# Moving sums of squares to ScalarE and step widths to GpSimd in a selective-scan stage

## The edit

VectorE's reduction over `sq` is dropped; ScalarE makes the squares head by head and writes their sums with its accumulator (12 short instructions in place of two). The last step of softplus, max(z, 0) + ln(1 + exp(-|z|)), was one VectorE instruction at k = 4; now ScalarE clips z in place (`Relu`) and GpSimd adds, after its multiply of k = 4. The key tables (`k_cos`, `k_sin`) are made by GpSimd after k = 5 instead of VectorE at k = 3. The product of step width and input, `du`, is made for two chunks of 128 channels in one instruction a quarter, ahead of the scan of k = 7, instead of one chunk at a time at k = 2 and k = 6.

```diff
@@ -90,7 +90,7 @@
 
         psum = ctx.enter_context(nc.psum_tensor("scan_psum", [P, 8, 512], F32))
         decay = [psum[:, 2 * i:2 * i + 2, :].rearrange("p b t -> p (b t)") for i in range(2)]
-        du = [psum[:, 4, SUB * i:SUB * i + SUB] for i in range(2)]
+        du = psum[:, 4, 0:2 * SUB].rearrange("p (c t) -> p c t", c=2)
         y = [psum[:, 5 + i, :] for i in range(2)]
         pro = psum[:, 7, :]
 
@@ -207,8 +207,8 @@
         act_u, act_dr, act_sp = sem("act_u"), sem("act_dr"), sem("act_sp")
         act_exp, act_y, act_kv, act_q = sem("act_exp"), sem("act_y"), sem("act_kv"), sem("act_q")
         dve_du, dve_dbu, dve_h = sem("dve_du"), sem("dve_dbu"), sem("dve_h")
-        act_z, dve_dl = sem("act_z"), sem("dve_dl")
-        dve_ss, act_rs = sem("dve_ss"), sem("act_rs")
+        act_z, pool_dl = sem("act_z"), sem("pool_dl")
+        act_rs, pool_kt = sem("act_rs"), sem("pool_kt")
         pool_nt, pool_rs, pool_qr = sem("pool_nt"), sem("pool_rs"), sem("pool_qr")
         pool_hc, pool_k = sem("pool_hc"), sem("pool_k")
         sp_mark, pool_mark = sem("sp_mark"), sem("pool_mark")
@@ -383,9 +383,27 @@
                 wait(pool, st_q[p], stored)
                 pool.tensor_tensor(qg[p][:, D:QW], n_r2[:, G:G + H], n_r0[:, G:G + H], ALU.mult).then_inc(pool_qr, 1)
 
+            def step(t, h, q):
+
+                g = 4 * t + q + 4
+                pool.wait_ge(act_sp, 3 * (g + 1))
+                wait(pool, act_exp, 32 * t)
+                wait(pool, dve_du, 4 * t)
+                pool.tensor_tensor(delta[1 - h][:, :, GRP * q:GRP * q + GRP], zg[:], sp_a[:], ALU.add
+                                   ).then_inc(pool_dl, 1)
+
+            def key_tables(g):
+                wait(pool, pool_k, 5 * g)
+                for out, table, i in ((k_cos, cos, 0), (k_sin, sin, 1)):
+                    pool.tensor_tensor(
+                        out[:].rearrange("p (a f) -> p a f", a=2),
+                        table[:, bass.ds(g * HALF, HALF)].unsqueeze(1).to_broadcast([P, 2, HALF]),
+                        one_ks[:, i, :].rearrange("p (a f) -> p a f", a=2), ALU.mult).then_inc(pool_kt, 1)
+
             def keys(g, p):
 
                 k = 5 * g
+                pool.wait_ge(pool_kt, 2 * (g + 1))
                 pool.wait_ge(pool_rs, g + 1)
                 pool.tensor_tensor(k_n[:], k_raw[:], k_rs[:].unsqueeze(2).to_broadcast([P, G, HD]),
                                    ALU.mult).then_inc(pool_k, 1)
@@ -415,6 +433,12 @@
                                            ALU.mult).then_inc(pool_hc, 1)
                     if k == 1 and parts.gather:
                         weights(s + 6, q % 2)
+                    if k == 4 and parts.second:
+                        step(t, h, q)
+                    if k == 5 and parts.fourth:
+                        if isinstance(t, int) and s == 3:
+                            pool.wait_ge(rope_ok, 1)
+                        key_tables(s - 3)
                     if k == 6 and parts.fourth:
                         rms(s - 3, (q + 1) % 2, 16 * half(t, q - 3))
                         keys(s - 3, (q + 1) % 2)
@@ -449,7 +473,7 @@
 
                     c, j, e = 2 * (q % 2) + k // 4, k % 4, 8 * s + k
                     if q % 2 == 0 and k == 0:
-                        act.wait_ge(dve_dl, 4 * t + 2 * (q // 2) + 2)
+                        act.wait_ge(pool_dl, 4 * t + 2 * (q // 2) + 2)
                     wait(act, dve_h, e - 1)
                     at = SUB * (q // 2)
                     for i in range(4):
@@ -472,9 +496,8 @@
                 def take_u():
                     g = s + 5
                     act.wait_ge(pe_u, g + 1)
-                    free = 8 * t + 4 * (q // 3)
-                    wait(act, dve_du, free)
-                    wait(act, pe_res, free)
+                    wait(act, dve_du, 4 * t + 2 * (q // 3))
+                    wait(act, pe_res, 8 * t + 4 * (q // 3))
                     k = (q + 1) % 4
                     nc.scalar.copy(u[h if q == 3 else 1 - h][:, :, GRP * k:GRP * k + GRP],
                                    pro.rearrange("p (c t) -> p c t", c=NCH)).then_inc(act_u, 1)
@@ -489,7 +512,7 @@
                 def add_bias():
                     g = s + 5
                     act.wait_ge(pe_z, g + 1)
-                    wait(act, dve_dl, g)
+                    wait(act, pool_dl, g)
                     for c in range(NCH):
                         za = nc.scalar.activation(zg[:, c, :], pro[:, GRP * c:GRP * c + GRP], ACT.Identity,
                                                   bias=dt_bias[:, c:c + 1])
@@ -502,6 +525,7 @@
                     nc.scalar.activation(sp_a[:], zg[:], ACT.Abs).then_inc(act_sp, 1)
                     act.wait_ge(act_sp, 3 * g + 1)
                     nc.scalar.activation(sp_a[:], sp_a[:], ACT.Exp, scale=-1.0).then_inc(act_sp, 1)
+                    nc.scalar.activation(zg[:], zg[:], ACT.Relu)
 
                 def softplus_ln():
                     g = s + 4
@@ -512,10 +536,12 @@
                     g, p = s - 2, q % 2
                     act.wait_ge(pe_q, g + 1)
                     wait(act, st_q[p], 16 * half(t, q - 2))
-                    wait(act, dve_ss, g)
+                    wait(act, act_rs, 3 * g)
                     nc.scalar.copy(qg[p][:, 0:D], pro)
-                    nc.scalar.activation(sq[:, G:G + H, :].rearrange("p h d -> p (h d)"), pro, ACT.Square
-                                         ).then_inc(act_q, 1)
+                    for i in range(H):
+                        sum_sq = nc.scalar.activation(sq[:, G + i, :], pro[:, HD * i:HD * i + HD], ACT.Square,
+                                                      accum_out=n_ss[:, G + i:G + i + 1])
+                    sum_sq.then_inc(act_q, 1)
 
                 def take_kv():
                     g, p = s - 3, (q + 1) % 2
@@ -524,13 +550,16 @@
                     wait(act, pool_k, 5 * g)
                     nc.scalar.copy(kvg[p][:, G * HD:KV], pro[:, G * HD:KV])
                     nc.scalar.copy(k_raw[:].rearrange("p g d -> p (g d)"), pro[:, 0:G * HD])
-                    nc.scalar.activation(sq[:, 0:G, :].rearrange("p g d -> p (g d)"), pro[:, 0:G * HD], ACT.Square
-                                         ).then_inc(act_kv, 1)
+                    for i in range(G):
+                        sum_sq = nc.scalar.activation(sq[:, i, :], pro[:, HD * i:HD * i + HD], ACT.Square,
+                                                      accum_out=n_ss[:, i:i + 1])
+                    sum_sq.then_inc(act_kv, 1)
 
                 def key_rms():
 
                     g = s - 3
-                    act.wait_ge(dve_ss, g + 1)
+                    act.wait_ge(act_q, g + 1)
+                    act.wait_ge(act_kv, g + 1)
                     wait(act, pool_qr, g)
                     nc.scalar.activation(n_mh[:], n_ss[:], ACT.Identity, scale=-0.5 / HD, bias=eps_half[:]
                                          ).then_inc(act_rs, 1)
@@ -738,67 +767,36 @@
                 dve.wait_ge(c_neg, 1)
                 nc.vector.tensor_scalar(neg_a[:], neg_a[:], -1.0, None, ALU.mult).then_inc(zero_ok, 1)
                 dve.wait_ge(c_a, 2)
-                nc.vector.memset(n_ss[:], 0.0).then_inc(rope_ok, 1)
+                dve.sem_inc(rope_ok, 1)
 
             def times_b(t, h, q, k):
 
                 c, j, e = 2 * (q % 2) + k // 4, k % 4, 8 * (4 * t + q) + k
                 if q % 2 == 0 and k in (0, 2):
                     dve.wait_ge(ld_bc[q // 2][k // 2], 16 * (t + 1))
-                if j == 0:
-                    dve.wait_ge(dve_du, 8 * t + 4 * (q // 2) + c + 1)
+                if k == 0:
+                    dve.wait_ge(dve_du, 4 * t + q + 1)
                 wait(dve, dve_h, e + 1 - RING)
-                nc.vector.tensor_tensor(dbu[:, k % RING, :, :], du[c % 2].unsqueeze(1).to_broadcast([P, 4, SUB]),
+                nc.vector.tensor_tensor(dbu[:, k % RING, :, :], du[:, c % 2, :].unsqueeze(1).to_broadcast([P, 4, SUB]),
                                         bc[q // 2][:, 4 * j:4 * j + 4, 0, :], ALU.mult).then_inc(dve_dbu, 1)
 
-            def prepare(t, h, b, c):
-
-                n = 8 * t + 4 * b + c
-                if c == 0:
-                    dve.wait_ge(dve_dl, 4 * t + 2 * b + 2)
-                wait(dve, dve_dbu, 4 * (n - 1))
-                at = SUB * b
-                nc.vector.tensor_tensor(du[c % 2], delta[h][:, c, at:at + SUB], u[h][:, c, at:at + SUB], ALU.mult
+            def prepare(t, h, q):
+
+                if q % 2 == 0:
+                    dve.wait_ge(pool_dl, 4 * t + q + 2)
+                wait(dve, dve_dbu, 8 * (4 * t + q))
+                at, c = SUB * (q // 2), 2 * (q % 2)
+                nc.vector.tensor_tensor(du, delta[h][:, c:c + 2, at:at + SUB], u[h][:, c:c + 2, at:at + SUB], ALU.mult
                                         ).then_inc(dve_du, 1)
 
             def quarter(t, h, q, parts):
                 s = 4 * t + q
-
-                def softplus():
```

(34 more changed lines are left out.)

## The program it belongs to

```python
u = einsum('bct,bcd->bdt', x, weights[conditions])            # conditioned input
x_dbl = einsum('bld,ed->ble', u, x_proj_w)                    # delta_r (128), B (16), C (16)
delta = softplus(einsum('blr,dr->bld', delta_r, dt_proj_w) + dt_proj_b)
A = -exp(A_log)
h = exp(delta * A) * h + (delta * u) * B_t                    # per token, channel and 16 states
y = sum over states of h * C_t, + u * D
x = x + y

q, k, v = x @ Wq.T, x @ Wk.T, x @ Wv.T
k = k * rsqrt(mean(k * k) + EPS) * (1 + k_norm_scale)         # q in the same way, 8 + 4 heads of 64
k = concat([k1 * cos - k2 * sin, k2 * cos + k1 * sin])        # rotary positions
...                                                           # paged attention, routed feed-forward
```

## The kernel as it stood

| what | value |
|---|---|
| time, median of 3 | 2246.5 us |
| the profiled execution, its time | 2239.75 us |
| its span | 2238.0 us |
| busy in the span | TensorE 88%, VectorE 65%, ScalarE 50%, GpSimd 53% |
| busy from 250 to 400 us (150 us of the scan stage) | TensorE 135.51, VectorE 150.00, ScalarE 101.08, GpSimd 120.89 us |
| granted TensorE clock, 250 to 400 us | 0.99 of full speed |
| idle before a GpSimd multiply, 100 to 1000 us, waiting for the scan | 160.9 us |
| reading an accumulator of ScalarE (attention stage) | 187 ns each, 0.10 us until the next one starts |

### Profiler output for the unedited kernel

How to read it: one execution, slowest core, us unless ns; L and a number is a source line. 1 busy time by engine, 2 the same in 40 slices (tenths; PEclk the granted TensorE clock), 3 DMA queues, 4 the chain that set the end, 5 groups by cost and what they waited for, 6 DMA issues and landing times. The chain is left out here.

```text
span 2238.0 us, 32225 instructions
## 1 busy us (share of the span) xinstructions
PE 1963.4 (88%) x9152; PEld 1265.0 (57%) x9152; DVE 1465.2 (65%) x2569; ACT 1111.3 (50%) x2953; POOL 1192.4 (53%) x1162
## 2 busy tenths in 40 slices
PE   5789988998998899887399889899897999999998
PEld 4666766666676666554255555555565444444444
DVE  6799999999999999995367667666675000000101
ACT  3666666666666666553266666666564101001010
POOL 1477788888778887775677777666650000000000
PEclk8899999999999999999599999999999999999999
DMA  4321333332233332211774444434430021110202
GB/s 151 148 106 68 120 125 125 115 122 94 112 120 125 124 124 106 92 53 43 232 234 133 127 132 132 115 111 122 112 94 21 20 68 31 49 51 28 80 0 69
DMA packets 138504, 225.70 MB, mean 101 GB/s; under 512 B 40611, under 2 KB 95910, under 8 KB 132962
## 3 DMA queue, kind: packets, MB, share of 16 engines
q1 hardware_dynamic: 105266, 161.93, 21.0%
q0 software_dynamic: 31744, 61.07, 9.9%
q10 hardware_dynamic: 1328, 0.91, 0.1%
HBM read 211.44 MB, written 40.51 MB: 113 GB/s over the span
## 5 line engine op out<-in xcount | busy, mean ns | idle before, releaser
L414 POOL TENSOR_TENSOR hid<-hid,bc 128x1024 f32<-128x1024 f32 x256 | 620.3, 2433 | 193.3 <-DVE hid L807 192.7
L935 PE MATMUL scan_psum<-hid,ident 128*128 128x256 f32 x2048 | 541.5, 395 | 107.9 <-POOL hid L414 107.9
L807 DVE TENSOR_TENSOR_SCAN hid<-scan_psum,dbu 128x1024 f32<-128x1024 f32 x256 | 581.8, 2273 | 3.9 <-ACT scan_psum L457 3.9
L935 PEld LDWEIGHTS scan_psum<-hid,ident 128*128 128x128 f32 x2048 | 384.3, 195 | 286.6 <-POOL hid L414 143.7
L457 ACT ACTIVATE scan_psum<-delta,neg_a 128x252 f32<-128x252 f32 x1024 | 423.8, 465 | 122.3 <-DVE hid L807 120.2
L751 DVE TENSOR_TENSOR dbu<-scan_psum,bc 128x1024 f32<-128x1024 f32 x256 | 307.2, 1200 | 0.1
L900 PE MATMUL scan_psum<-w_qkv,x 128*128 128x512 f32 x512 | 260.8, 595 | 3.9 <-ACT sq L517 2.4
L1615 PE MATMUL ffn_psum<-xs_in,w 128*128 128x512 f32 x512 | 227.5, 607 | 9.2 <-DMA xs_in<-xs_scratch 9.2
L1130 POOL DMA_INDIRECT kv<-in_kv_rows,old_now x192 | 187.7, 978 | 87.9 <-POOL new_now L1126 48.6
L1578 ACT ACTIVATE ffn_hid<-ffn_psum,b 128x512 f32<-128x512 f32 x64 | 44.0, 687 | 379.1 <-PE ffn_psum L1615 379.1
L1138 POOL DMA_INDIRECT kv<-kv_scratch,new_now x192 | 198.5, 1034 | 61.7 <-issue 57.0
(11 more groups left out here) (171 smaller groups left out, 2489.8 us busy)
## 6 DMA issues: line engine op xcount, KB each, us to landing
bc<-bc_scratch SPq DMA_DIRECT2D x32, 2048.0 KB, 7.4
q_scratch<-qg SPq DMA_DIRECT2D x32, 260.0 KB, 2.1
q_in<-q_scratch SPq DMA_DIRECT2D x32, 260.0 KB
x_pair<-in_x_pairs SPq DMA_DIRECT2D x32, 256.0 KB, 2.8
xt<-in_x_tp SPq DMA_DIRECT2D x16, 512.0 KB, 8.6
x_scratch<-x SPq DMA_DIRECT2D x16, 512.0 KB, 2.9
kv_scratch<-kvg SPq DMA_DIRECT2D x32, 256.0 KB, 2.0
w<-in_w SPq DMA_DIRECT2D x8, 1024.0 KB, 8.5
```

Source lines behind the costliest of these rows:

```text
L414: pool.tensor_tensor(hid[:, r, :, :], hid[:, r, :, :], bc[q // 2][:, 4 * j:4 * j + 4, 1, :], ALU.mult).then_inc(pool_hc, 1)
L807: nc.vector.tensor_tensor_scan(hid[:, k % RING, :, :].rearrange("p n t -> p (n t)"), decay[k % 2], dbu[:, k % RING, :, :].rearrange("p n t ...
L935: mm = nc.tensor.matmul(yc, ident[:], hid[:, k % RING, i, :], start=False, stop=(k % 4 == 3 and i == 3))
```

## Measured

The kernel now needs 1.4% more time.

The changed kernel took 2278.72 us (median of 8, 2271.36 to 2282.98) against 2244.86 us for the kernel before (median of 8): a ratio of 1.0143, with a 95% interval from 1.0126 to 1.0159. It is 33.9 us slower. The profiled execution took 2271.08 us with a span of 2269.3 us, 31.3 us more than the span before.

A forecast was written before the change was run, and what follows sets the result against it. VectorE was taken to set the pace at 30.2 us a quarter; a late chain after scan 4 makes it 31.0. Some 24 full quarters lose 19 us, the last five give back about 8: 2258 us, range 2228 to 2286.

The forecast's parts named there:

- What VectorE saves, 3.0 us per quarter, leaving 27.2: On VectorE, reduction, step width, tables and one product go, with overlaps 3.0 us; alone it would need 27.2 us per quarter.
- Scan 6 starts about 2.1 us late: After scan 4, GpSimd's multiply, step width, ScalarE's bias and exponentials run in turn, so scan 6 starts about 2.1 us late.
- The next quarter's scan 0 is 3.8 us late in all: From the end of scan 4, the chain through bias, projection and squares takes 15.5 us against VectorE's 11.7: 3.8 late.
- Some 24 full quarters lose 0.8 us each, 19 us; the last five give back about 8: Full quarters take 31.0 us instead of 30.2, losing 19 us; the last five, without a bias, give back about 8.
- The strongest way to the other side: Projection and squares shrink into slack, only scan 6 is late, quarters take 29.4 us, time near 2219; chance of faster 0.30.
- The squares on ScalarE: Copy and eight short squares with accumulators take about 2.7 us against 1.0, before the exponentials of the next scan 0.

## Looking back

### Why the prediction was right or wrong

The main cause of the measured outcome is a wait that came with the step width's new place. The step width is made from zg, the buffer of the projected values, and ScalarE writes the next group's projection plus bias to zg, so this bias step waits for the step width. On VectorE it was made before scan 4; on GpSimd it stands behind the 2.36 us multiply of scan 4, and the bias started 3.8 us after the end of scan 4 instead of 0.1 us ahead of it (one quarter of each profile). The scans, idle 0.1 us before in the 900 us from 100 to 1000 us, now waited 101.9 us. With only the wait of the bias taken away (the clipped values kept in another buffer, all work where the change had put it) the kernel took 2180.92 us instead of 2278.72. With the wait kept and the step width made one multiply earlier it took 2184.73 us.

- **What VectorE saves, 3.0 us per quarter, leaving 27.2: right.** The last four quarters, which have no bias to wait for, took 27.1 us.
- **Scan 6 starts about 2.1 us late: right.** It waited 2.05 us for its exponentials in the quarter at 596 us.
- **The next quarter's scan 0 is 3.8 us late in all: nearly right.** The chain took 14.8 us from the end of scan 4 (590.0 to 604.84), not 15.5: the bias to the query copy 6.1 us, within the 6 to 7 of the forecast, but copy and eight squares only 2.07 us instead of 2.7. A regular full quarter took 30.7 us, forecast 31.0.
- **"Some 24 full quarters lose 0.8 us each, 19 us; the last five give back about 8": the sum that failed.** 2258 us, 11.5 above the kernel before, was forecast; the loss was 33.9 us, inside the range but three times the sum. The full quarters without a fall of the clock lost less than forecast, 0.6 us each, and the last stretch of the scan gave back 13.2 us, more than the 8 forecast. What was missing lay elsewhere, in three terms that the sum put at nothing (times of the two profiled executions, which are 31.3 us apart):
  - The first three quarters were counted as neither loss nor gain. They have the late bias, and no tables or reduction whose removal could pay for it; they lost 8.9 us (92.2 instead of 83.3; with the bias's wait taken away they took 81.8).
  - The projection was costed at full clock after a longer wait. TensorE stood still 3.3 us before it in nearly every quarter, and in seven (one of them among the first three) the granted clock then fell, to 0.56 between 625 and 628 us: those took 32.2 to 33.2 us, and the six among the full quarters lost about 9 us more than the 30.75 us of a regular one. Once, ScalarE stood still for 1.63 us for nothing that the profile shows, and that quarter took 32.6 us; in the kernel before, ScalarE has such a stop too, of 1.93 us, but the quarter took only 0.15 us longer. So the 24 full quarters lost 25.9 us.
  - Nothing was set down for what follows the scans: from the start of the last two to the first attention exponential took 4.5 us more, 2.8 us of it because TensorE waits there for the longer squares and 1.7 us because it ran at a lower clock after one of these waits. Attention, where no line was changed, took 6.1 us more, but this is not shown to come from the change: in the profiled executions of all six kernels, with the same attention, it took 633.4 to 644.7 us, least in the slowest kernel, and TensorE's busy time in it went along, 559 to 570 us at a granted clock of 0.95 to 0.93.
- **The strongest way to the other side, 2219 us with only scan 6 late: did not happen.** Projection and squares did not shrink into slack: scan 0 of the next quarter still came 1.04 us late and the scan after it 0.37 us. Even with the wide squares back in the changed kernel, TensorE stood still 3.8 us and ran at the lower clock in 24 of 25 quarters, and the time was 2302.65 us.
- **The squares on ScalarE were counted as part of the loss: so in the scan stage only because the bias is late.** There they lengthen a chain that the late bias makes critical. In the kernel before, moved alone, they gained 21 us (2226.84 us), though even there they cost some 4 us behind the last scans.

Not settled: which part of the 33.9 us varies from run to run with the clock, and what the key tables and the merged product are worth, since neither was moved alone.

### What to carry to other kernels

When a step moves to another engine, look up who overwrites its inputs and from where in its own list that writer now waits: the cost was not the 1.26 us of the step but its place behind a 2.36 us multiply. Give the step a private input, or put it ahead of the long instruction, before judging the move; either was worth over 90 us here. Then run the sum over the first and last rounds of the loop as well, and ask whether a matrix engine that now stands still for microseconds comes back at its full clock.

### What the hardware showed unasked

TensorE's clock answered differently to waits of nearly the same length at the same place: after 3.8 us of standing still the first pair took 2.04 us instead of 1.10 in 24 of 25 quarters of the kernel with the wide squares back (in the other one the clock fell about 1 us later) and in the one such quarter of the changed kernel, after 3.3 us in 4 of 23 of the changed kernel, and in two more quarters of that kernel the clock fell a little later (0.69 from 815 to 819 us).

Sums by ScalarE's accumulator cost less than their rows say: a square of 64 columns reads 0.248 us and the read behind it 0.234, but the next square starts only 0.2 us after the one before.

The merged product escapes a delay that one of the two small ones had. Before, products of 128x256 took 0.40 us where they started 0.15 us ahead of a GpSimd multiply and 1.70 us where GpSimd was multiplying already; the merged one, just ahead of a multiply, took 0.67 us, and that multiply 2.71 us instead of 2.36. The Trainium skill, "SBUF — State Buffer", "SBUF: two separate sides", says that a VectorE instruction with two SBUF inputs and a GpSimd instruction that reads SBUF exclude each other for a whole instruction; these four durations agree with it.
